# Two more warm-up products, a sixth raw input buffer, and new orders for three engines in a fused convolution, matrix product and expert kernel

**Profile.** One profiled execution on the slowest core, in us unless ns is written; L12 is line 12 of the kernel. 1 busy time (PEld: TensorE's weight loads), 2 busy tenths in 40 slices (PEclk: granted clock), 3 DMA queues, 4 the chain that ended last, 5 costly groups with the idle time before them and its releaser, 6 DMA issues.

```text
span 164.1 us, 2668 instructions; the slowest of 8 cores (160.9 to 164.1 us)
## 1 busy us (share of the span) xinstructions
PE 155.5 (95%) x761; PEld 126.9 (77%) x761; DVE 114.3 (70%) x220; ACT 65.6 (40%) x125; POOL 0.9 (1%) x8
## 2 busy tenths in 40 slices
PE   6799998999998999699999999999999999999993
PEld 5544696889897889498968888888888888888893
DVE  0128889598698478988899999999728993331121
ACT  3038759972524345544871453991000730000000
POOL 2000000000000000000000000000000000000000
PEclk9999999999999999999999999999999999999999
DMA  4939999998205000000998000003740523111111
GB/s 93 232 107 225 301 277 311 349 339 279 69 0 129 0 0 4 2 0 9 188 323 216 6 2 0 4 0 130 259 124 0 192 77 121 64 64 64 64 68 64
DMA packets 8782, 19.50 MB, mean 119 GB/s; under 512 B 1104, under 2 KB 1872, under 8 KB 8144
## 3 DMA queue, kind: packets, MB, share of 16 engines
q1 hardware_dynamic: 8624, 19.29, 38.9%
q10 hardware_dynamic: 144, 0.04, 0.2%
HBM read 15.13 MB, written 4.19 MB: 118 GB/s over the span
## 4 chain that ended last, share of the span: by engine, by line
PE 69%; DVE 13%; DMA 6%; issue 5%; ACT 3%; DVEq 0%; SPq 0%; ACTq 0%
PE ps_y L467 22%; PE ps_x L467 18%; PE ps_y L475 7%; PE ps_x L475 6%; PE ps_y L455 5%; PE ps_x L435 4%; DMA ws_raw<-w_side 4%; DVE y_raw L855 3%; ACT a_hi L646 3%; DMA cond_sb<-cond_both 2%; PE ps_x L421 2%; DVE w_raw L890 1%; PE ps_y L404 1%; PE ps_y L544 1%; DVE ws_lo L870 1%
## 5 line engine op out<-in xcount | busy, mean ns | idle before, releaser
L467 PE MATMUL ps_y<-b_lo,a_hi 128*128 128x512 f32 x64 | 25.1, 392 | 0.5 <-DVE b_lo L877 0.5
L467 PE MATMUL ps_y<-b_hi,a_hi 128*128 128x512 f32 x64 | 25.2, 393 | 0.2 <-ACT b_hi L684 0.2
L467 PE MATMUL ps_y<-b_hi,a_lo 128*128 128x512 f32 x64 | 25.0, 390 | 0.0
L939 DVE TENSOR_TENSOR res<-ps_x,res 128x512 f32<-128x512 f32 x15 | 10.2, 688 | 14.4 <-PE ps_x L475 9.7
L684 ACT ACTIVATE b_hi<-w_raw 128x512 fp32r<-128x512 f32 x24 | 13.1, 622 | 16.8 <-PE ps_y L467 16.8
L467 PE MATMUL ps_x<-b_lo,a_hi 128*128 128x512 f32 x44 | 17.2, 392 | 0.3 <-DVE b_lo L877 0.3
L467 PE MATMUL ps_x<-b_hi,a_hi 128*128 128x512 f32 x44 | 17.3, 394 | 0.0
L467 PE MATMUL ps_x<-b_hi,a_lo 128*128 128x512 f32 x44 | 17.2, 390 | 0.0
L646 ACT ACTIVATE a_hi<-y_raw 128x512 fp32r<-128x512 f32 x16 | 10.1, 628 | 14.8 <-DVE y_raw L855 14.8
L939 DVE TENSOR_TENSOR res<-ps_y,res 128x512 f32<-128x512 f32 x16 | 10.8, 685 | 7.3 <-PE ps_y L475 7.3
L855 DVE STREAM_TRANSPOSE y_raw<-ps_x 128x512 f32<-128x512 f32 x15 | 10.6, 711 | 6.7 <-PE ps_x L435 6.4
(11 more groups left out here) (98 smaller groups left out, 262.6 us busy)
## 6 DMA issues: line engine op xcount, KB each, us to landing
x_raw<-x_conv SPq DMA_DIRECT2D x16, 258.0 KB, 6.5
w_raw<-w_main SPq DMA_DIRECT2D x4, 1024.0 KB, 15.0
res<-x_rows SPq DMA_DIRECT2D x16, 256.0 KB, 6.2
out_rows<-res SPq DMA_DIRECT2D x15, 256.0 KB, 2.1
ws_raw<-w_side SPq DMA_DIRECT2D x2, 504.0 KB, 6.8
lw_raw<-w_lora SPq DMA_DIRECT2D x1, 896.0 KB, 9.0
toep_raw<-toep SPq DMA_DIRECT2D x4, 128.0 KB, 5.5
out_rows<-res SPq DMA_DIRECT2D x2, 128.0 KB, 1.7
```

The costliest lines, as they stand in the source:

```text
L467: last = nc.tensor.matmul(bank, a[:, slot, step, :], b[:, matrix % 2, step, :], start=(start and step == 0 and i == 0), stop=(stop and ste ...
L939: nc.vector.tensor_tensor(res[:, quad, :], bank, res[:, quad, :], ALU.add).then_inc(done, 1)
```

**Timings so far.**

| what | value |
|---|---|
| time, median of 3 runs (lowest to highest) | 166.17 us (165.68 to 166.51) |
| the profiled execution's own time / its span on core 7 | 165.76 us / 164.1 us |
| spans of cores 0 to 3 | 160.9, 161.5, 161.5, 161.6 us |
| spans of cores 4 to 7 | 163.5, 162.6, 164.0, 164.1 us |
| granted clock of all cores | 0.999 to 1.000 |
| PE busy / DVE busy / ACT busy (core 7) | 155.5 / 114.3 / 65.6 us |
| PE's waits, all together (core 7) | 5.8 us |
| DVE busy from 14 to 28 us | 12.59 of 14 us |
| DVE busy from 42 to 56 us / 68 to 75 us | 12.00 of 14 us / 6.34 of 7 us |
| SP's issue of chunks 4 and 5 of x, begins / takes | 4.33 / 6.97 us |
| SP's issue of the side weights, begins | 11.34 us |
| load of `cond_sb` on core 7, issue to landing | 1.06 to 5.04 us |

**Computes.**

```python
def cond(x, c, weight, c_weight, bias):            # x (128, 64, 1024)
    out = conv1d(x, weight, padding=4, groups=4)   # 9 taps, 64 channels
    return out + (c @ c_weight.T)[:, :, None] + bias[None, :, None]

def ffn(y):                                        # y (128, 64, 1024)
    xf = y.reshape(-1, 1024)
    base = xf @ base_W.T                           # 1024 x 1024
    top_vals, top_idx = top_k(xf @ gate_W.T, 2)    # 28 experts
    gate = zeros.at[rows, top_idx].add(softmax(top_vals))
    h = einsum('nd,erd->ner', xf, lora_A)          # rank 8
    h = h * (gate * 2.0)[:, :, None]
    return base + einsum('ner,eor->no', h, lora_B)

out = x + ffn(cond(x, ...))
```

**Modification.** There are nine warm-up products and not seven. There are six raw x buffers and not five (the room comes from `condw_rep`, which now lies in another buffer's place). Convolution 9 stands ahead of `side(3)`, and convolutions 11, 12 and 13 each stand one place earlier. The lists of ScalarE and VectorE hold the same operations in another order; `take_g` now does one half per call.

```diff
-X_RAW = 5
+X_RAW = 6
-WARM_UP = 7
+WARM_UP = 9
...
 # TensorE
             side(1)
             convolve(8)
             product2(1)
+            convolve(9)
             side(3)
-            convolve(9)
             convolve(10)
             side(4)
+            convolve(11)
             product1(2)
-            convolve(11)
+            convolve(12)
             product2(2)
-            convolve(12)
+            convolve(13)
             side(5)
-            convolve(13)
             convolve(14)
             side(6)
...
 # ScalarE, the first third
-            for chunk in range(UNSEEDED, CONV_BANKS):
-                seed_bias(chunk)
+            for n in range(1, 4):
+                seed_bias(n)
+            split_toep(2)
+            seed_bias(4)
+            split_x(4)
             split_y(0)
-            seed_bias(4)
+            split_x(5)
+            seed_bias(5)
             split_y(1)
-            seed_bias(5)
-            split_toep(2)
-            split_x(4)
+            split_ws(0)
             split_y(2)
-            split_x(5)
-            split_ws(0)
+            split_ws(1)
+            seed_bias(6)
             split_y(3)
-            split_ws(1)
-            split_y(4)
-            seed_bias(6)
-            split_y(5)
-            split_toep(3)
-            split_x(6)
             for step in range(HSTEPS):
                 split_b(M_B11, step)
+            split_x(6)
+            split_toep(3)
+            split_x(7)
+            seed_bias(7)
+            split_y(4)
+            split_y(5)
...
 # VectorE, the first part
             transpose_y(1)
-            split_y(0)
-            split_y(1)
-            transpose_y(2)
             split_toep(2)
             split_x(4)
+            split_y(0)
+            transpose_y(2)
+            split_x(5)
+            split_y(1)
+            split_ws(0)
             split_y(2)
-            transpose_y(3)
-            split_x(5)
-            split_ws(0)
+            split_ws(1)
+            for n in range(3, 6):
+                transpose_y(n)
             split_y(3)
-            split_ws(1)
-            transpose_y(4)
-            transpose_y(5)
-            split_y(4)
-            split_y(5)
+            for step in range(HSTEPS):
+                split_b(M_B11, step)
             split_toep(3)
             split_x(6)
-            for step in range(HSTEPS):
-                split_b(M_B11, step)
             split_x(7)
+            split_y(4)
...
 # VectorE, around the first product behind the convolutions
             add_c11(2)
+            sum_s3(2)
+            for step in range(HSTEPS):
+                sum_t4(step)
+            split_b(M_T2, 0)
             transpose_y(15)
+            split_b(M_T2, 1)
+            split_b(M_T2, 2)
             split_y(15)
+            split_b(M_T2, 3)
             gate_hidden(0, 0)
```

More of the change, by code:

```diff
@@ L112, in build_program @@
         side_sb = sb("side_sb", [P, TILES, SIDE])
-        with nc.sbuf_tensor("y_b", [P, BANK], F32) as y_b:
+        with nc.sbuf_tensor("y_b", [P, BANK], F32) as y_b, \
+                nc.sbuf_tensor("condw_rep", [COND, GROUPS, PH, GC], F32) as condw_rep:
             pass
@@ L137, in build_program @@
                 nc.sbuf_tensor("x_hi", [P, X_HI, XCOLS], F32R) as x_hi, \
-                nc.sbuf_tensor("condw_rep", [COND, GROUPS, PH, GC], F32) as condw_rep, \
                 nc.sbuf_tensor("cond_sb", [COND, COND_COLS], F32) as cond_sb:
@@ L148, in build_program @@
             pass
-        sb("conv_room", [P, max((X_RAW + X_HI) * XCOLS + 5 * GROUPS * P + COND_COLS + 64,
+        sb("conv_room", [P, max((X_RAW + X_HI) * XCOLS + 4 * GROUPS * P + COND_COLS + 64,
                                 QUADS * BANK + 4 * TILES * P + GATE_TILES * HID)])
@@ L706, in exp_gate, with take_g @@
                 nc.scalar.activation(ed[:, :], diff[:, :], ACT.Exp).then_inc(exp_ready, 1)
-            def take_g(batch):
+            def take_g(batch, k):
                 act.wait_ge(g_transposed, batch + 1)
-                for k in range(2):
-                    nc.scalar.activation(g_hi[0:HALF, k, batch * BANK:(batch + 1) * BANK], gate_bank(batch, k), ACT.Copy
-                                         ).then_inc(g_hi_ready, 1)
+                nc.scalar.activation(g_hi[0:HALF, k, batch * BANK:(batch + 1) * BANK], gate_bank(batch, k), ACT.Copy
+                                     ).then_inc(g_hi_ready, 1)
             def split_lw(cols, k):
@@ L731, in _ @@
             split_y(2)
-            split_x(5)
-            split_ws(0)
+            split_ws(1)
+            seed_bias(6)
             split_y(3)
-            split_ws(1)
-            split_y(4)
-            seed_bias(6)
-            split_y(5)
-            split_toep(3)
-            split_x(6)
             for step in range(HSTEPS):
                 split_b(M_B11, step)
-            copy_side(0)
-            seed_bias(7)
-            split_x(7)
-            copy_side(2)
-            seed_bias(8)
@@ L748, in _ @@
-            copy_p1(0)
-            split_toep(0)
-            split_toep(1)
-            for step in range(HSTEPS):
[L752 to L756, removed]
+            split_x(6)
[4 more added lines that the diff above has]
+            split_y(5)
+            for step in range(3):
+                split_b(M_B21, step)
+            copy_p1(0)
@@ L757, in _ @@
+            split_b(M_B21, 3)
+            copy_side(0)
+            split_x(8)
+            seed_bias(8)
+            split_y(6)
+            split_toep(0)
+            split_x(9)
+            seed_bias(9)
+            copy_p1(1)
+            split_toep(1)
+            copy_side(2)
+            seed_bias(10)
             split_y(7)
-            seed_bias(10)
-            split_x(9)
-            copy_side(1)
             seed_bias(11)
             split_x(10)
+            copy_side(1)
+            split_x(11)
@@ L763, in _ @@
             split_y(8)
             seed_bias(12)
+            split_x(12)
+            split_y(9)
+            seed_bias(13)
             copy_side(3)
-            split_x(11)
-            split_y(9)
+            split_x(13)
+            exp_gate(0)
             split_y(10)
-            seed_bias(13)
+            seed_bias(14)
             copy_side(4)
-            split_x(12)
+            split_x(14)
+            split_y(11)
+            seed_bias(15)
             copy_p1(2)
-            seed_bias(14)
@@ L774, in _ @@
[L774 to L778, removed]
+            split_x(15)
             split_y(12)
-            copy_side(5)
             seed_p1(0)
-            split_x(15)
+            split_a(0)
+            split_a(1)
             split_y(13)
             seed_p1(1)
+            copy_side(5)
+            split_a(2)
             split_y(14)
+            seed_p1(2)
             copy_side(6)
-            split_a(0)
-            split_a(1)
@@ L789, in _ @@
-            seed_p1(2)
             copy_p1(3)
+            for step in range(HSTEPS):
+                split_b(M_T2, step)
             split_y(15)
-            split_a(2)
             seed_p1(3)
             for step in range(HSTEPS):
-                split_b(M_T2, step)
-            split_a(3)
+                split_b(M_T3, step)
             copy_side(7)
-            for step in range(HSTEPS):
-                split_b(M_T3, step)
-            split_a(4)
+            for k in range(3, 7):
+                split_a(k)
@@ L801, in _ @@
             exp_gate(1)
[L802 to L806, removed]
-            split_a(7)
[L808 to L813, removed]
+            take_g(0, 0)
+            take_g(0, 1)
+            split_lw(0, 0)
+            split_lw(0, 1)
+            split_lw(1, 0)
@@ L814, in _ @@
+            split_lw(1, 1)
+            for step in range(3):
+                split_b(M_T1, step)
+            split_a(7)
+            split_a(8)
+            split_b(M_T1, 3)
+            for k in range(9, 14):
                 split_a(k)
+            take_g(1, 0)
+            take_g(1, 1)
+            split_a(14)
             for step in range(HSTEPS):
                 split_b(M_B22, step)
-            for k in range(12, 16):
+            for k in range(15, 19):
                 split_a(k)
@@ L820, in _ @@
                 split_b(M_T4, step)
-            for k in range(16, UNITS):
-                split_a(k)
+            split_a(19)
         @block.vector
@@ L1037, in _, with take_g @@
             GATE_STEPS = 2 * GATE_TILES + 1 + 8
[L1039 to L1044, removed]
+            def take_g(batch, k):
+                dve.wait_ge(g_hi_ready, 2 * batch + k + 1)
+                at = slice(batch * BANK, (batch + 1) * BANK)
+                nc.vector.tensor_tensor(g_lo[0:HALF, k, at], gate_bank(batch, k), g_hi[0:HALF, k, at].bitcast(F32),
+                                        ALU.subtract).then_inc(g_lo_ready, 1)
             def split_lw(cols, k):
@@ L1083, in _ @@
+            split_x(8)
+            split_y(6)
             split_toep(0)
+            split_x(9)
+            sum_s1(0)
```

(121 more changed lines are left out.)

**Effect.** New time over old: 0.9642, so faster.

The kernel after took 160.12 us (median of 10 runs, 159.84 to 161.94) against 166.17 us: ratio 0.9642, 95% interval 0.9603 to 0.9680, so 5.3 to 6.6 us were saved. In some executions, of any kernel here, the cores of one die were granted a lower clock and took longer (one of the kernel before took 183.31 us); the ratios and intervals leave those out. The profiled execution took 160.19 us; its slowest core is now core 5 with a span of 158.6 us, and the others span 157.0 to 158.1 us.

A forecast was written before the change was run, and what follows sets the result against it. TensorE was taken to bound the kernel, busy 155.5 of 164.1 us. Minus 2.8 us at the start and 3.0 us of waits, together 5.8 us, small new waits offset, gave 160.4 us, between 158.3 and 163.4.

The forecast's parts named there:

- The total: Whole kernel: gains of 5.8 us, small new waits made up for by small gaps that go; 160.4 us.
- Two more warm-up products take 2.8 us off the start of the last core: TensorE's start on core 7: two more products fill the 0.97 us idle ahead of the bias product; minus 2.8 us.
- The waits between the convolutions give 3.0 us: Middle of TensorE's work: new order removes 2.2 us at two side products and 0.8 us at two weight matrices.
- The sixth buffer lets the side weights go out sooner, which the earlier start needs: Early loads: chunk 5, side weights and first matrix are issued before convolution 0 is over; no gain of its own stated.
- Small new waits of some tenths: Against the gains: new waits of some tenths of a us, made up for by small gaps going in the first side product.
- The sums of t4 ahead of the first split of t2 may hold TensorE: VectorE's list, little room: four sums of about 0.6 us now stand ahead of that split; named as a counter-effect.
- The way to the other side: Rewritten in-order lists: an early entry waits for something late; 3 us at two places, about 169 us; chance of slower 0.05.

**Why the prediction was right in its total, and wrong in two of its terms.**

The main cause of the outcome is that TensorE no longer waits between 16 and 88 us: on two cores with the same start, its work behind the convolutions came 5.57 us sooner, of a gain of 5.5 us in the slowest span (164.1 to 158.6 us) and 6.05 us in the time. The new order of TensorE, the new lists of ScalarE and VectorE and the sixth buffer do this together; which entries of the lists matter most was not separated. With TensorE's old order put back under the new lists the kernel took 167.21 us, 7.1 us more than the kernel after (a new wait of 2.7 us ahead of a half-size product, and 1.8 us more in that product at a lower clock, are part of it on the slowest core); with the new order under the old lists it took 2.35% more than the kernel before (there the two waits ahead of side products were 2.0 and 2.4 us long, before 0.6 and 1.6 us, and behind the longer one the side product took 4.4 to 4.6 us and not 2.8 us, at a lower clock). With five buffers in the new kernel it took 162.27 us.

- **The total.** 160.4 us was forecast, within 158.3 to 163.4 us, and 160.12 us was measured. The sum of the gains was forecast as 5.8 us. That it met is luck: 2.8 us were expected from the start and none came, 3.0 us from the waits and 5.6 us came.
- **"Two more warm-up products take 2.8 us off the start of the last core": wrong.** This is the step that failed. Alone, they left the time as it was (165.69 us beside 165.67 us): the slowest core had no idle time ahead of its bias product any more, and still ended the first four convolutions at 16.04 us, against 16.03 us before. The prediction took the idle time ahead of the bias product for the cause of the half rate behind it. Two cores of the trace before speak against that, and could have been read beforehand (start, time it spans, idle before; core 3, then core 5): 0.80 us of idle time with a fast bias product, 0.20 us with a slow one.

```profile
5.53 1.04 PE L404 MATMUL ps_y<-cond_sb,condw_rep 128*128 128x16 f32 x8 [0.80 <-DVE condw_rep L1053]
...
4.94 1.86 PE L404 MATMUL ps_y<-cond_sb,condw_rep 128*128 128x16 f32 x8 [0.20 <-DVE condw_rep L1053]
```

  What differs is when a core's full rate begins, and that varies from core to core and from one execution to the next. The two products made it late on fewer cores (28 of 80 core spans over 162.4 us, against 63 of 104), so what TensorE does before may bear on it; but of eight cores at least one was late in every execution, and the slowest sets the time. In the new kernel the two products are worth about 0.7 us (160.83 us with seven). The Trainium skill, TensorE: Matmul & The Clock Gate, section "What's actually happening", has the engine start at the lower clock until activity releases it, and adds that the monitor runs free of the kernel, so that the number of slow matmuls at the start differs between runs; the runs agree: in one execution of the kernel before, the full rate began at about 10.7 us on core 7 and before 5.3 us on core 0, and core 7 spanned 160.5 us in one execution of it and 164.5 us in another.
- **"The waits between the convolutions give 3.0 us": right in kind, too small.** They gave 5.6 us. The term took the idle time that the profile lists for four waits. The two ahead of side products, listed as 2.2 us, cost 2.5 us by the starts of the matmuls around them: before the longer one, 2.23 us lie between two starts (67.33 and 69.56 us) that are 0.47 us apart otherwise, so 1.76 us for a listed 1.60 us. The first step of the matrix that product 6 reads cost 0.50 us for a listed 0.3 us. For the stretch from the end of the first four convolutions to convolution 6 only 0.5 us stood in the sum, for the first weight matrix; 2.28 us were lost there in truth, in many pieces: 0.76 and 0.41 us at the first step of that matrix, 0.31 us in convolution 5, 0.24 and 0.26 us in the first side product (again by distances between starts), and smaller ones. Of these the 0.41 and 0.31 us were listed too, as waits of 0.2 us each, and were left out of the sum; those in the side product were not listed. The list counts from an end of the matmul before that is modelled.
- **"The sixth buffer lets the side weights go out sooner, which the earlier start needs": right in the effect, wrong in the reason.** They were issued at 5.3 to 5.7 us instead of 11.34 us (8.6 to 8.8 us on cores with a fast start). With five buffers the new kernel took 162.27 us, 2.1 us more; there the core with the slow start had them issued at 11.13 us and began convolution 6 at 28.76 us and not at 27.20 us, while a core with the fast start had them at 8.66 us and spanned 157.7 us. So it is the slow start that needs the buffer. In the old kernel a sixth buffer changed nothing that could be measured.
- **"Small new waits of some tenths": partly.** On six of the eight cores a new wait of 0.4 or 0.5 us stands in the first side product; on the slowest core there is none. With a fast start, as on core 7, ScalarE's and VectorE's splits set that stretch: the start of convolution 6 lay at 29.48 us (slow start) and 26.29 us (fast start) before, and lies at 27.20 and 25.89 us after. A slow start so costs 1.3 us by then, and not 3.2 us, and the slowest core gained most: 5.5 us in the span, against 3.5 us for two cores with a fast start (160.9 and 157.4 us).
- **"The sums of t4 ahead of the first split of t2 may hold TensorE": did not happen.** The wait of 0.3 us there went too, though VectorE was busy for 6.50 of 7 us from 68 to 75 us (6.34 before).
- **The way to the other side, a list entry that waits for something late and holds all behind it,** is real: it is what the order and the lists each do without the other. In the whole change the lists fit: between the start and 88 us no core lists a wait of TensorE over 0.5 us.

**What to carry to other kernels.**

When several engines work through fixed lists, the order of one and the lists of the others are a single schedule: move both or neither, and expect that half of such a change may lose time rather than gain half (here the new lists without the new order took 1.0% more than the kernel before, the new order without the new lists 2.35% more). Size the gain of removed waits from the distances between the starts of the matmuls on either side of them, compared with an undisturbed stretch, and not from the listed idle time, and count the short ones too; here four waits listed with 3.0 us cost 3.8 us, and all together 5.6 us were gained. Before a difference between cores is given a cause, read the supposed cause on all cores of the trace.

**What was not expected of the hardware.**

- TensorE's full rate at the start begins at a time that differs between cores of one execution: in the kernel after, the weight loads already took 0.19 us at 6.82 us on core 7, and on core 5 they took 0.34 us until 10.10 us and 0.19 us at 10.70 us. The granted clock in the records says 1.00 all through this stretch; the half rate, that of the lower level (1.2 GHz), is seen only in the durations.

```profile
10.10 0.34 PEld L421 LDWEIGHTS ps_x<-x_raw,toep_raw 128*128 128x128 f32 x1 [0.52 <-issue]
10.70 0.19 PEld L421 LDWEIGHTS ps_x<-x_raw,toep_raw 128*128 128x128 f32 x1 [0.26 <-issue]
```

- One wait of about 2.7 us in the middle of dense work, with TensorE's old order under the new lists, was followed by about 3 us at half rate on six of eight cores, a further 1.8 us lost on the slowest; behind the wait of 1.6 us of the kernel before, core 7's side product took 3.02 us and not 2.79 us, at a granted clock of 1.00. With the new order under the old lists, on another chip, whose granted clock was lower elsewhere too (0.92 on core 0 from 40 to 50 us, where TensorE waits for nothing), waits of 2.3 to 2.4 us were followed by the half rate on all eight cores, and waits of 1.8 to 2.1 us on five.
